# The first feed-forward by token tiles, its rounding constant taken off on the way out of PSUM, and the context keys' norm by a repeated mean

## The chip, the cores and the metric

The program runs on eight cores of one Trainium2 chip, two for each of four batch entries: each core computes the whole first layer for its entry and half of the query rows of the second. The time is the device time of the slowest core in microseconds. A core has five engines with queues of their own: TensorE (PE, with its weight loads PEld), VectorE (DVE), ScalarE (ACT), GpSimd (POOL) and SyncE (SP, transfers here). They work in order and wait for one another through semaphores.

## What is computed

Two layers, each a cross attention and a feed-forward with residuals. The change touches the feed-forward of the first layer (quantised activations and ternary weights) and the norm of the context keys of the second attention:

```
def _activation_quant(x):
    scale = 127.0 / clip(max(abs(x), axis=-1), 1e-05)
    return clip(round(x * scale), -128, 127) / scale
def _weight_quant(w):
    scale = 1.0 / clip(mean(abs(w)), 1e-05)
    return clip(round(w * scale), -1, 1) / scale
_bitlinear = lambda x, w: einsum('bsi,oi->bso', _activation_quant(x), _weight_quant(w))
h = silu(_bitlinear(x, w1)) * _bitlinear(x, w2)      # 256 -> 704
out = _bitlinear(h, w3)                              # 704 -> 256
...
rms_norm = lambda x, w: x * rsqrt(mean(square(x), axis=-1) + 1e-6) * w
k_ctx = rms_norm((h_ctx_kv @ wk_ctx).reshape(B, T, 4, 128), k_norm_w)
```

## The kernel before

The kernel is hand-scheduled. Each stage is a block in which every engine has its own list of instructions; a barrier of all engines stands between blocks. `first_attention` is followed by `first_ffn` (L681), `second_attention` (L910 on) and `second_ffn`. Activations lie as two tiles of 128 tokens (`TB` = 2), 256 features each. PSUM is four `pair` tensors of 1024 f32 columns in the first two blocks.

Two strands run through `first_ffn`. The feed-forward itself: the layer norm (`norm_means`, `norm_roots`, `normalise`, result `xn`), the scale from the largest magnitude, rounding by adding `MAGIC` (1.5 x 2^23) in one VectorE instruction (`q`) and taking it off in the next (`hq`, bf16), transposes, copy to `hqT`, gate products into `G[t]` and up products into `U[t]` for both tiles, Silu on ScalarE, the product `h`, its largest magnitude over both tiles in one reduction, rounding again in two steps (`h`, then `h2`), transposes, copy by ScalarE (`h2T`), the product with `W3`, and residual and statistics for the next norm on VectorE. `keep_warm` puts products of zeros into TensorE's list where it would wait (13 of them behind the up products). The weights were made ternary in the block before.

The context strand makes the keys and values of the second attention that don't depend on the first layer. `context_value` (the second of its products stands at the end of `first_attention`), `context_keys` and ScalarE's squares and copies (`csq`, `crs`); `context_means` gives the mean square of each key as one column, by eight products with one column of 1/128; `context_roots` takes 8 roots for each partition, `diagonals` inverts them and multiplies an identity by each, `context_scales` multiplies a matrix of ones with these diagonals, so that each key's factor stands on every partition, and `context_keys_out` multiplies the keys by it. GpSimd splits values and keys into a high and a low bf16 half in place (`split_in_place`, in `context_gpsimd`), values as soon as they are out, keys behind `context_keys_out`.

The second attention begins with its own norm on VectorE, the five rope tables multiplied by norm weights (L1065), then the low half of the normed input `hT` (L1067), for which TensorE's key products (L1198) wait.

## Time and profile before

| | us |
|---|---|
| median of 3 runs | 210.76 (209.74 to 212.01) |
| profiled execution | 210.25 |
| span of its slowest core (core 4) | 208.5 |
| spans of the eight cores | 204.1 to 208.5 |
| busy on core 4: PE, DVE, ACT, POOL | 183.1, 141.9, 95.7, 91.4 |

A span runs from a core's first instruction to its last. Times in the timelines count from its start. A timeline row merges instructions that follow one another: start, time covered, engine, line, operation, output and inputs by the program's names, partitions x elements, how many, and in brackets how long the engine was idle before and who released it. "PEclk" is the granted TensorE clock as a share of full speed.

### The profile page before, as it was taken

The numbers are of one execution on the slowest core, as the hardware profiler recorded it, in microseconds if no ns is written. First come the engines' busy times: TensorE is split into PE (matmuls) and PEld (weight loads), VectorE is DVE, ScalarE is ACT, GpSimd is POOL, SyncE is SP. The second block draws the span as 40 slices with busy tenths as digits, with TensorE's granted clock in tenths as the row PEclk, the third lists the DMA queues.
The fourth block names the chain that finished last, engine by engine and source line by source line (L and its number), as shares of the span: only waits on it lengthen the run. The fifth ranks groups of instructions, "written<-read, shape, count | busy, mean of one in ns | idle before, by whom it ended". The sixth has DMA issues, their size and how long they took to land. (4 is left out here: it accounts for less than half of the span.)

```text
span 208.5 us, 3868 instructions; the slowest of 8 cores (204.1 to 208.5 us)
## 1 busy us (share of the span) xinstructions
PE 183.1 (88%) x1505; PEld 131.5 (63%) x1515; DVE 141.9 (68%) x316; ACT 95.7 (46%) x195; POOL 91.4 (44%) x105
## 2 busy tenths in 40 slices
PE   6558699999899889569899988999998999999994
PEld 2246466746455643339683466677875889888872
DVE  6379787765993857857996656858564761765673
ACT  2112489946435611513546467564626374322220
POOL 8996247589100300300079999999950000000000
PEclk9788999999999959999996999999999999999999
DMA  5899999980000000049998000000000000000000
GB/s 156 238 303 316 321 274 326 317 286 22 2 3 0 0 0 0 3 120 270 313 306 309 21 3 0 3 0 0 3 0 2 3 3 0 0 3 2 3 0 25
DMA packets 11608, 20.61 MB, mean 99 GB/s; under 512 B 1732, under 2 KB 7494, under 8 KB 11334
## 3 DMA queue, kind: packets, MB, share of 16 engines
q1 hardware_dynamic: 10374, 19.48, 30.3%
q10 hardware_dynamic: 928, 0.79, 1.3%
q0 software_dynamic: 288, 0.10, 0.5%
q8 instruction: 12, 0.20, 0.4%
q14 instruction: 6, 0.05, 0.1%
HBM read 20.33 MB, written 0.13 MB: 98 GB/s over the span
## 5 line engine op out<-in xcount | busy, mean ns | idle before, releaser
L826 POOL TENSOR_TENSOR kv_room<-kv_room 128x512 bf16<-128x512 f32 x6 | 6.6, 1119 | 47.5 <-DVE kv_room L1093 17.0
L1639 PE MATMUL d<-zm,WB 128*128 128x256 bf16 x168 | 19.3, 273 | 0.3 <-DVE zm L1513 0.3
L463 DVE TENSOR_REDUCE NM<-pair 128x2 bf16<-128x512 f32 (+1 forms) x24 | 15.8, 688 | 5.2 <-PE pair L578 3.1
L1639 PEld LDWEIGHTS d<-zm,WB 128*128 128x128 bf16 x168 | 16.3, 98 | 2.3 <-issue 0.5
L1016 ACT ACTIVATE E<-c,bias,rq 128x512 f32<-128x512 f32 x16 | 12.3, 775 | 5.5 <-DVE bias L1108 5.5
L1117 DVE TENSOR_TENSOR ropeT<-c,ropeT 128x512 bf16<-128x512 f32 x16 | 10.7, 685 | 5.6 <-ACT ropeT L1024 5.6
L826 POOL TENSOR_TENSOR WB<-WB 128x448 bf16<-128x448 f32 x16 | 14.3, 945 | 0.0
L1248 PE MATMUL c<-kv_room,QT 128*128 128x512 bf16 x44 | 13.7, 426 | 0.4
L1024 ACT ACTIVATE ropeT<-c 128x512 bf16<-128x512 f32 x16 | 9.2, 599 | 9.4 <-PE c L1260 9.4
L79 ACT ACT_TABLE_LOAD x8 | 10.3, 1283 | 3.4 <-issue 3.3
L1103 DVE TENSOR_REDUCE nm<-c 128x1 f32<-128x512 f32 x16 | 10.6, 682 | 1.5 <-PE c L1249 1.5
L1273 PE MATMUL c<-kv_room,ropeT 128*128 128x128 bf16 x144 | 10.1, 219 | 1.3 <-DVE ropeT L1117 1.2
L1273 PEld LDWEIGHTS c<-kv_room,ropeT 128*128 128x128 bf16 x144 | 8.9, 96 | 2.8 <-DVE ropeT L1117 1.8
L1654 PE MATMUL d<-WQ,WDA 128*128 128x256 bf16 x84 | 10.3, 272 | 0.0
L85 PE MATMUL pair<-warm 128*128 128x512 bf16 x29 | 8.4, 434 | 1.5 <-POOL warm L294 1.3
L1260 PE MATMUL c<-identf,E 128*128 128x128 f32 x64 | 9.1, 273 | 0.0
L388 ACT ACTIVATE kv_room<-pair 128x512 f32<-128x512 f32 x15 | 8.0, 618 | 2.5 <-PE pair L602 2.5
L1654 PEld LDWEIGHTS d<-WQ,WDA 128*128 128x128 bf16 x84 | 8.1, 98 | 1.3 <-DVE WQ L1539 0.2
L826 POOL TENSOR_TENSOR WQ<-WQ 128x4096 bf16<-128x4096 f32 x1 | 7.0, 7018 | 4.0 <-DMA WQ<-WQ_in 4.0
L367 ACT ACTIVATE Qt<-pair,cols 99x512 bf16<-99x512 f32 x8 | 5.6, 707 | 6.1 <-PE pair L534 6.1
L826 POOL TENSOR_TENSOR WO<-WO 128x4096 bf16<-128x4096 f32 x1 | 7.0, 7019 | 3.0 <-DMA WO<-WO_in 3.0
L476 DVE CAST Qt<-pair 2x512 bf16<-2x512 f32 x8 | 5.6, 696 | 3.9 <-PE pair L592 3.8
(308 smaller groups left out, 476.1 us busy)
## 6 DMA issues: line engine op xcount, KB each, us to landing
WB<-WB_in SPq DMA_DIRECT2D x1, 3584.0 KB, 18.0
WQ<-WQ_in SPq DMA_DIRECT2D x1, 2048.0 KB, 16.6
WO<-WO_in SPq DMA_DIRECT2D x1, 2048.0 KB, 21.7
WG<-WG_in SPq DMA_DIRECT2D x1, 1792.0 KB, 15.7
WDA<-WDA_in SPq DMA_DIRECT2D x1, 1792.0 KB, 25.3
raw<-w12T_in SPq DMA_DIRECT2D x1, 1408.0 KB, 14.8
WA<-WA_in SPq DMA_DIRECT2D x1, 1024.0 KB, 24.5
WD<-WD_in SPq DMA_DIRECT2D x1, 896.0 KB, 20.3
```

Source lines behind the costliest of these rows:

```text
L79: act.activation(p.idle[:, :], p.eps[:, 0:1], function)
L463: v.tensor_reduce(out, src, AX.X, ALU.max, negate=True).then_inc(s_fa, 1)
L826: return g.tensor_tensor(half(words, 1), words_f32(words), half(words, 0), ALU.subtract)
L1016: act.activation(E[:, u % 2, h, :], Sb(h)[:, :], ACT.Exp, bias=bias[:, u % 2, h:h + 1], scale=rq[:, 1, REP1 * u + h:REP1 * u + h + 1], acc ...
L1024: act.activation(PTs[:, i % 4, 0, :], turned(u, k)[:, :], ACT.Copy).then_inc(s_phi, 1)
L1103: ch.add(v.tensor_reduce(nm[:, u % 2, h:h + 1], Sb(h)[:, :], AX.X, ALU.max, negate=True))
L1117: v.tensor_tensor(PTs[:, i % 4, 1, :], turned(u, k)[:, :], PTs[:, i % 4, 0, :], ALU.subtract).then_inc(s_plo, 1)
L1248: pe.matmul(Sb(h)[:, :], half(QT[:, REP1 * u + h, :, :], x), half(p.KT[:, u, :, :], y), start=(i == 0), stop=False)
L1260: mm = pe.transpose(turned(u, k)[:, h * P:(h + 1) * P], E[:, u % 2, h, k * P:(k + 1) * P], p.identf[:, :])
L1273: mm = pe.matmul(bank[6][:, h * P:(h + 1) * P], PTs[:, i % 4, x, h * P:(h + 1) * P], half(p.V[:, k, u * HD1:(u + 1) * HD1, :], y), start=( ...
L1639: mm = pe.matmul(lora(m, w), half(p.WB[:, w, t, m * P:(m + 1) * P, :], x), zm[:, y, w, t, :], start=(i == 0), stop=(i == 3 * ET1 - 1))
L1654: mm = pe.matmul(ranks(t), half(p.WDA[:, m, t * P:(t + 1) * P, :], x), HW[:, y, m, :], start=(m == 0 and i == 0), stop=(m == MT1 - 1 and i ...
```

## The change

In `first_ffn` VectorE adds the constant to the activations by tile, TensorE transposes the f32 values with the constant in them, and VectorE takes it off while it copies out of PSUM (`hqT`). Gate and up products signal apart (`s_g`, `s_u`), so that Silu waits for the gate only. h is multiplied, reduced, scaled and rounded tile by tile, in one chain for each, transposed as f32 into `U[t]`, and copied to bf16 by two engines: ScalarE takes the first four of six blocks with a bias of minus the constant, VectorE the last two. The W3 product goes to `G[t]`. (In the list below, removed lines that the kernel above already shows are left out from h on.) Fillers are now 6 ahead of the first transposes, 10 behind the up products, 4 between the tiles' transposes and 6 at the end.

The context strand: the second value product moves from the end of the first attention to the head of `first_ffn`. The mean square is made by two f32 products of 128x512 with the whole matrix of 1/128, which puts it on every partition; ScalarE takes two roots of 128x512 instead of one of 128x8; VectorE inverts them, two reciprocals of 128x512 written where the keys will stand. `diagonals` (for these keys) and `context_scales` fall away. The multiplication by key and norm weight (`context_keys_scale`) and GpSimd's four splits move to the second attention: the multiplications ahead of the rope tables, the splits to the head of GpSimd's list. `crs` now lies in the room of `diag`.

```diff
-    p.csq, p.crs = (p.PT[:, i, 0:2 * CH].rearrange("p (c n) -> p c n", c=2) for i in range(2))
+    p.csq = p.PT[:, 0, 0:2 * CH].rearrange("p (c n) -> p c n", c=2)
+    p.crs = p.diag.rearrange("p c n -> p (c n)").rearrange("p (c n) -> p c n", c=2)
...
-                context_value(p, pe, 1)
...
-        CS = [G[t][:, CH:2 * CH] for t in range(TB)]
-        turned = U[0][:, 512:768].bitcast(BF16)
...
+        turned = [U[1][:, 512 * t:512 * t + KD * P] for t in range(TB)]
+        front = 4
...
-                context_gpsimd(p, g)
+                g.memset(less[:, :], -MAGIC).then_inc(s_less, 1)
...
-                    act.wait_ge(s_a, t + 1)
+                    act.wait_ge(s_g, t + 1)
                     act.activation(sil[:, t, :], G[t][:, 0:HID0], ACT.Silu, scale=sa[:, 0, t:t + 1]).then_inc(s_sil, 1)
+                act.wait_ge(s_less, 1)
                 for t in range(TB):
                     act.wait_ge(s_ht, t + 1)
-                    src = G[t][:, 0:HT0 * 64].bitcast(BF16).rearrange("p (k n) -> p k n", n=P)
-                    act.activation(h2T[:, t, :, :], src, ACT.Copy).then_inc(s_h2T, 1)
+                    act.activation(h2T[:, t, 0:front, :], U[t][:, 0:front * P].rearrange("p (k n) -> p k n", n=P), ACT.Identity, bias=less[:, 0:1]).then_inc(s_front, 1)
...
-                    ch.add(v.tensor_scalar(q[:, t, :], p.xn[:, t, :], qs[:, 0, t:t + 1], MAGIC, ALU.mult, ALU.add))
-                ch.wait()
-                v.tensor_scalar(hq[:, :, :], q[:, :, :], MAGIC + 127.0, MAGIC, ALU.min, ALU.subtract).then_inc(s_hq, 1)
+                    v.tensor_scalar(q[:, t, :], p.xn[:, t, :], qs[:, 0, t:t + 1], MAGIC, ALU.mult, ALU.add).then_inc(s_q, 1)
                 ch.link(v.tensor_scalar(qs[:, 1, :], am[:, :], 1.0 / 127.0, None, ALU.mult))
                 for i in range(2):
                     v.tensor_scalar(sa[:, i, :], qs[:, 1, :], p.mean[:, i:i + 1], None, ALU.mult).then_inc(s_sa, 1)
-                v.wait_ge(s_tr, 1)
-                v.tensor_copy(hqT[:, :, :], turned.rearrange("p (k n) -> p k n", k=KD)).then_inc(s_hqT, 1)
-                s = p.ctx_sems
-                diagonals(p, v, s["rms"], s["inv"], s["diag"], 1)
+                for t in range(TB):
+                    v.wait_ge(s_tr, t + 1)
+                    v.tensor_scalar(hqT[:, :, t * P:(t + 1) * P], turned[t].rearrange("p (k n) -> p k n", k=KD), MAGIC + 127.0, MAGIC, ALU.min, ALU.subtract).then_inc(s_hqT, 1)
+                for i in range(2):
+                    context_keys_out(p, v, i)
                 v.wait_ge(s_sa, 2)
                 for t in range(TB):
+                    peak, inv, up, down = (hm[:, i, t:t + 1] for i in range(4))
                     v.wait_ge(s_sil, t + 1)
...
+                    v.wait_ge(s_u, t + 1)
+                    ch.link(v.scalar_tensor_tensor(h[:, t, :], U[t][:, 0:HID0], sa[:, 1, t:t + 1], sil[:, t, :], ALU.mult, ALU.mult))
+                    ch.link(v.tensor_reduce(peak, h[:, t, :], AX.X, ALU.max, apply_absolute_value=True))
+                    ch.link(v.tensor_scalar(peak, peak, 1e-5, None, ALU.max))
+                    ch.link(v.reciprocal(inv, peak))
+                    ch.link(v.tensor_scalar(up, inv, 127.0, None, ALU.mult))
+                    v.tensor_scalar(h[:, t, :], h[:, t, :], up, MAGIC, ALU.mult, ALU.add).then_inc(s_h2, 1)
+                    ch.add(v.tensor_scalar(down, peak, 1.0 / 127.0, p.mean[:, 2:3], ALU.mult, ALU.mult))
                 for t in range(TB):
...
+                    v.wait_ge(s_ht, t + 1)
+                    v.tensor_scalar(h2T[:, t, front:HT0, :], U[t][:, front * P:HT0 * P].rearrange("p (k n) -> p k n", n=P), MAGIC + 127.0, MAGIC,
+                                    ALU.min, ALU.subtract).then_inc(s_back, 1)
                 ch.wait()
                 for t in range(TB):
...
                     v.wait_ge(s_y, t + 1)
...
+                    v.scalar_tensor_tensor(p.X[:, t, :], G[t][:, 0:D], hm[:, 3, t:t + 1], p.X[:, t, :], ALU.mult, ALU.add).then_inc(s_x, 1)
                     v.wait_ge(s_x, t + 1)
                     ch.add(v.bn_stats(p.ln_stats[:, t, :], p.X[:, t, :]))
...
+                context_value(p, pe, 1)
                 context_keys(p, pe, 1)
                 context_means(p, pe)
-                keep_warm(p, pe, p.pair[3][:, 0:512], 4)
...
                 pe.wait_ge(p.ctx_sems["vout"], TB)
+                keep_warm(p, pe, p.pair[0][:, 512:1024], 6)
                 for t in range(TB):
+                    pe.wait_ge(s_q, t + 1)
+                    for k in range(KD):
+                        mm = pe.transpose(turned[t][:, k * P:(k + 1) * P], q[:, t, k * P:(k + 1) * P], p.identf[:, :])
+                    mm.then_inc(s_tr, 1)
+                pe.wait_ge(p.ctx_sems["rms"], 2)
+
+                def gate_or_up(t, o, dst, done):
+                    for n0, n1 in ((0, 512), (512, HID0)):
+                        for k in range(KD):
+                            mm = pe.matmul(dst[:, n0:n1], hqT[:, k, t * P:(t + 1) * P], p.W12[:, k, o + n0:o + n1], start=(k == 0), stop=(k == KD - 1))
+                    mm.then_inc(done, 1)
+
+                for t in range(TB):
+                    pe.wait_ge(s_hqT, t + 1)
                     if t == 1:
                         pe.wait_ge(p.ctx_sems["rs"], 2)
...
-                    context_scales(p, pe, t, CS[t])
-                keep_warm(p, pe, G[0][:, 0:512], 13)
+                    gate_or_up(t, 0, G[t], s_g)
+                    gate_or_up(t, HID0, U[t], s_u)
+                pe.wait_ge(s_sil, 1)
+                keep_warm(p, pe, G[0][:, 0:512], 10)
                 for t in range(TB):
                     pe.wait_ge(s_h2, t + 1)
                     for k, n in blocks:
...
+                        mm = pe.transpose(U[t][0:n, k * P:(k + 1) * P], h[:, t, k * P:k * P + n], p.identf[:, :])
                     mm.then_inc(s_ht, 1)
+                    if t == 0:
+                        keep_warm(p, pe, G[0][:, 0:512], 4)
                 for t in range(TB):
...
+                    pe.wait_ge(s_front, t + 1)
+                    pe.wait_ge(s_back, t + 1)
                     for k, n in blocks:
...
+                        mm = pe.matmul(G[t][:, 0:D], h2T[0:n, t, k, :], p.W3[0:n, k, :], start=(k == 0), stop=(k == HT0 - 1))
                     mm.then_inc(s_y, 1)
+                keep_warm(p, pe, U[0][:, 0:512], 6)
...
-        for n in range(4):
-            mm = pe.matmul(p.pair[1][:, 4 * c + n:4 * c + n + 1], p.csq[:, c, n * P:(n + 1) * P], p.mean128[:, 0:1], start=True, stop=True)
-    mm.then_inc(p.ctx_sems["ms"], 1)
+        pe.matmul(p.pair[1][:, c * CH:(c + 1) * CH], p.mean128[:, :], p.csq[:, c, :], start=True, stop=True).then_inc(p.ctx_sems["ms"], 1)
 
 
 def context_roots(p, act):
-    act.wait_ge(p.ctx_sems["ms"], 1)
-    act.activation(p.krms[:, 0, :], p.pair[1][:, 0:2 * KV1], ACT.Sqrt, bias=p.eps[:, 2:3]).then_inc(p.ctx_sems["rms"], 1)
+    for c in range(2):
+        act.wait_ge(p.ctx_sems["ms"], c + 1)
+        act.activation(p.csq[:, c, :], p.pair[1][:, c * CH:(c + 1) * CH], ACT.Sqrt, bias=p.eps[:, 2:3]).then_inc(p.ctx_sems["rms"], 1)
...
-def context_scales(p, pe, c, out):
-
-    pe.wait_ge(p.ctx_sems["diag"], 1)
-    pe.matmul(out, p.ones[:, :], p.diag[:, 4 * c:4 * c + 4, :], start=True, stop=True).then_inc(p.ctx_sems["rep"], 1)
-
-
-def context_keys_out(p, v, c, scales):
-    v.wait_ge(p.ctx_sems["rep"], c + 1)
-    v.wait_ge(p.ctx_sems["rs"], c + 1)
-    v.scalar_tensor_tensor(words_f32(p.KT[:, 2 * c:2 * c + 2, 0:T1, :]), p.crs[:, c, :].rearrange("p (g n) -> p g n", g=2),
-                           p.qkw[:, 1:2], scales.rearrange("p (g n) -> p g n", g=2), ALU.mult, ALU.mult).then_inc(p.ctx_sems["kt"], 1)
-
-
-def context_gpsimd(p, g):
-    for t in range(TB):
-        g.wait_ge(p.ctx_sems["vout"], t + 1)
-        split_in_place(g, p.V[:, t, :, :]).then_inc(p.ctx_sems["vlo"], 1)
-    for c in range(2):
-        g.wait_ge(p.ctx_sems["kt"], c + 1)
-        split_in_place(g, p.KT[:, 2 * c:2 * c + 2, 0:T1, :]).then_inc(p.ctx_sems["ktlo"], 1)
+def context_keys_out(p, v, c):
+    v.wait_ge(p.ctx_sems["rms"], c + 1)
+    v.reciprocal(words_f32(p.KT[:, 2 * c:2 * c + 2, 0:T1, :]), p.csq[:, c, :].rearrange("p (g n) -> p g n", g=2)).then_inc(p.ctx_sems["inv"], 1)
+
+
+def context_keys_scale(p, v, c):
+    words = words_f32(p.KT[:, 2 * c:2 * c + 2, 0:T1, :])
+    v.wait_ge(p.ctx_sems["inv"], c + 1)
+    v.scalar_tensor_tensor(words, p.crs[:, c, :].rearrange("p (g n) -> p g n", g=2), p.qkw[:, 1:2], words, ALU.mult, ALU.mult).then_inc(p.ctx_sems["kt"], 1)
...
+                for c in range(2):
+                    g.wait_ge(p.ctx_sems["kt"], c + 1)
+                    split_in_place(g, p.KT[:, 2 * c:2 * c + 2, 0:T1, :]).then_inc(p.ctx_sems["ktlo"], 1)
+                for t in range(TB):
+                    split_in_place(g, p.V[:, t, :, :]).then_inc(p.ctx_sems["vlo"], 1)
...
+                for i in range(2):
+                    context_keys_scale(p, v, i)
```

TensorE around the barrier into `first_ffn`, before (`WVC` the value weights, `CTS` the context, `WKC` the key weights; the branches are the barrier):

```order
L841 MATMUL pair<-WVC,CTS 128x512 x6
L271 UNCONDITIONAL_BRANCH
L777 UNCONDITIONAL_BRANCH
L854 MATMUL pair<-CTS,WKC 128x256 x12
L870 MATMUL pair<-mean,PT 128x1 x8
L85 MATMUL pair<-warm 128x512 x4
L785 MATMUL pair<-identb,hq 128x128 x4
```

and in the changed kernel:

```order
L272 UNCONDITIONAL_BRANCH
L775 UNCONDITIONAL_BRANCH
L845 MATMUL pair<-WVC,CTS 128x512 x6
L858 MATMUL pair<-CTS,WKC 128x256 x12
L873 MATMUL pair<-PT,mean 128x512 x2
L85 MATMUL pair<-warm 128x512 x6
L785 MATMUL pair<-identf,q 128x128 x4
```

The value product has come behind the barrier, eight one-column products have become two of 512 columns, and the transposes read f32.

VectorE in `first_ffn` from the activations' copy on, before (`kv_room` holds the keys and values of the second attention and the diagonals):

```order
L751 COPY hqT<-pair 128x512
L882 RECIPROCAL krms<-krms 128x8
L884 TENSOR_TENSOR kv_room<-identf,krms 128x1024
L757 SCALAR_TENSOR_TENSOR h<-pair,sa,sil 128x704 x2
L759 TENSOR_REDUCE hm<-h 128x2
L760 TENSOR_SCALAR hm<-hm 128x2
L761 RECIPROCAL hm<-hm 128x2
L762 TENSOR_SCALAR hm<-hm 128x2
L764 TENSOR_SCALAR h<-h,hm 128x704 x2
```

and in the changed kernel, to the end of the first tile's chain:

```order
L749 TENSOR_SCALAR hqT<-pair 128x2x128 x2
L893 RECIPROCAL kv_room<-PT 128x2x256 x2
L757 SCALAR_TENSOR_TENSOR h<-pair,sa,sil 128x704
L758 TENSOR_REDUCE hm<-h 128x1
L759 TENSOR_SCALAR hm<-hm 128x1
L760 RECIPROCAL hm<-hm 128x1
L761 TENSOR_SCALAR hm<-hm 128x1
L762 TENSOR_SCALAR h<-h,hm 128x704
L763 TENSOR_SCALAR hm<-hm,mean 128x1
```

The reciprocal of 8 elements and the diagonals have gone, two reciprocals of 512 elements stand ahead of h, and the chain runs for one tile before the next begins.

VectorE at the head of the second attention, from the normed input to the low half `hT`, before:

```order
L109 TENSOR_SCALAR xn<-X,ln_mv,ln_rs 128x256 x2
L1065 TENSOR_SCALAR ropeK<-ropeK,qkw 128x256 x2
L1065 TENSOR_SCALAR ropeQ<-ropeQ,qkw 128x128 x3
L1067 TENSOR_TENSOR hT<-c,hT 128x512
L1071 TENSOR_TENSOR ropeT<-c,ropeK 128x512
```

and in the changed kernel:

```order
L109 TENSOR_SCALAR xn<-X,ln_mv,ln_rs 128x256 x2
L899 SCALAR_TENSOR_TENSOR kv_room<-kv_room,qkw 128x2x256 x2
L1064 TENSOR_SCALAR ropeK<-ropeK,qkw 128x256 x2
L1064 TENSOR_SCALAR ropeQ<-ropeQ,qkw 128x128 x3
L1066 TENSOR_TENSOR hT<-c,hT 128x512
```

The two scalings stand between the normed input and the tables.

## Rows read from the trace of the kernel before

**Rows 1.** The spans of the cores: core 0 and core 4.

```profile
core 0: 206.8 us, clock 0.967
...
core 4: 208.5 us, clock 0.959
```

**Rows 2.** Timeline of core 0, first feed-forward and the end before it.

```profile
68.24 1.51 PE L841 MATMUL pair<-WVC,CTS 128*128 128x512 bf16 x6
...
68.90 0.43 DVE L507 BATCH_NORM_STATS2 ln_stats<-X 128x6 f32<-128x256 f32 x1
...
70.08 1.47 PE L854 MATMUL pair<-CTS,WKC 128*128 128x256 bf16 x12 [0.33 <-PEq L271]
...
71.39 1.90 PE L870 MATMUL pair<-mean,PT 128*128 128x1 f32 x16
...
75.34 0.42 DVE L751 COPY hqT<-pair 128x512 bf16<-128x512 bf16 x1
...
75.82 2.56 PE L796 MATMUL pair<-W,hqT 128*128 128x512 bf16 x16 [0.52 <-DVE hqT L751]
...
78.22 2.23 PE L891 MATMUL pair<-kv_room,ones 128*128 128x512 f32 x4
78.24 2.00 DVE L757 SCALAR_TENSOR_TENSOR h<-pair,sa,sil 128x704 f32<-128x704 f32 x2 [1.11 <-ACT sil L724]
...
80.28 2.97 PE L85 MATMUL pair<-warm 128*128 128x512 bf16 x13
...
80.28 1.62 DVE L759 TENSOR_REDUCE hm<-h 128x2 f32<-128x1408 f32 x1
...
82.54 1.08 DVE L764 TENSOR_SCALAR h<-h,hm 128x704 f32<-128x704 f32 x2
...
84.24 1.19 PE L806 MATMUL pair<-identb,h 128*128 128x128 bf16 x12 [0.99 <-DVE h L767]
...
85.77 1.80 PE L811 MATMUL pair<-W,h2T 128*128 128x256 bf16 x12 [0.34 <-ACT h2T L728]
```

**Rows 3.** Stretches of core 4: length, busy of PE, PEld, DVE, ACT, POOL, PEclk, DMA share, GB/s.

```profile
4.80:7.40 2.60, 0.00 (x0) 0.00 (x0) 2.12 (x6) 0.30 (x2) 2.60 (x9) 1.00 0.73 160
7.40:11.10 3.70, 2.95 (x8) 1.43 (x8) 0.28 (x1) 0.98 (x2) 3.55 (x11) 0.54 0.99 312
...
72.30:79.10 6.80, 5.76 (x20) 3.13 (x22) 3.21 (x8) 1.80 (x4) 0.00 (x0) 0.50 0.00 0
```

**Rows 4.** Groups of VectorE instructions, core 4: busy us, mean ns of one, idle before.

```profile
L470 DVE RECIPROCAL rinv<-pair 128x16 f32<-128x16 f32 x4 | 1.0, 251 | 0.0
...
L882 DVE RECIPROCAL krms<-krms 128x8 f32<-128x8 f32 x2 | 0.4, 194 | 0.0
...
L451 DVE COPY Vaug<-valid 128x16 f32<-128x16 f32 x1 | 0.2, 172 | 0.0
```

**Rows 5.** Timeline of core 0, head of the second attention.

```profile
88.87 0.25 DVE L92 BATCH_NORM_AGGREGATE ln_mv<-ln_stats 128x2 f32<-128x6 f32 x2 [0.32 <-PEq L705]
...
89.68 0.74 DVE L109 TENSOR_SCALAR xn<-X,ln_mv,ln_rs 128x256 f32<-128x256 f32 x2
...
90.34 0.61 DVE L1065 TENSOR_SCALAR ropeK<-ropeK,qkw 128x256 f32<-128x256 f32 x2
...
90.47 0.66 PE L1191 MATMUL c<-identf,xn 128*128 128x128 f32 x4
90.86 0.67 DVE L1065 TENSOR_SCALAR ropeQ<-ropeQ,qkw 128x128 f32<-128x128 f32 x3
...
91.80 0.69 DVE L1067 TENSOR_TENSOR hT<-c,hT 128x512 bf16<-128x512 f32 x1 [0.27 <-ACT hT L988]
...
92.63 2.78 PE L1198 MATMUL c<-hT,WK 128*128 128x256 bf16 x24 [1.50 <-DVE hT L1067]
```

**Rows 6.** Instructions of L109 on core 0, 69 to 73 us: ns shortest/median/longest.

```profile
L109 DVE TENSOR_SCALAR xn<-X,ln_mv,ln_rs x2: 414/800/1185, 70.9 to 71.2; 128x256 f32<-128x256 f32 x2
```

**Rows 7.** Timeline of core 0, GpSimd's splits in the first feed-forward.

```profile
70.07 2.19 POOL L826 TENSOR_TENSOR kv_room<-kv_room 128x512 bf16<-128x512 f32 x2 [17.16 <-POOLq L271]
```

38 lines of the change are left out of this document (3 added, 35 removed).

## Prediction, made before the changed kernel ran

> **What bounds the kernel now.** I read the spans of the cores first. The profiled execution took 210.25 us, its slowest core (core 4) spans 208.5 us, so 1.75 us lie around the span; the runs shown have a median of 210.76. Core 0 spans 206.8 [rows 1]. In the timeline of the stretch that the change rewrites (the first feed-forward, 70.08 to 88.87 us on core 0, 18.79 us) the reader should see that no engine is a bound by its load: TensorE, VectorE and ScalarE hand one another the tile, and each hand-over is on the path [rows 2, 5]. Core 4 pays more in its block because it ran gate and up at half the granted clock: 0.50 over 6.8 us [rows 3]. That loss is core 4's only, so I build the sum on core 0, whose block had full clock, and take the slowest core after to be one like it. Nothing in the stretches shown waits for a transfer, and the work behind them is handed on in the same way, so I let a later start of the second attention pass through to the end in full.
>
> **Barrier.** Before, TensorE ended the first attention with the second context value product (68.24 + 1.51 = 69.75) while VectorE was done at 69.33; the new block opened at 70.08 [rows 2]. The product moves behind the barrier, so the block opens 0.4 us earlier: **-0.4**.
>
> **Block of the first feed-forward.** I count from its opening.
> TensorE's head. Value product 1.3 us (its row's 1.51 with the tail taken off), keys 1.3 (70.08 to 71.39), two f32 products of 128x512 with the repeated mean, priced at the two f32 products of L891, 78.22 to 80.28, 2.06; six filler matmuls at 2.97/13 each, 1.35 [rows 2]. Sum 6.0. The VectorE side needs less: its normalisation loses the delay of the splits (1185 ns instead of 414 for one instruction, [rows 6]), and the scaled activations are ready at about 3.5. So the transposes start at 6.0, where TensorE frees itself. Four f32 transposes take 0.66 [rows 5], the copy of 128x512 out of PSUM 0.42 [rows 2]; by tile that is 0.33 and about 0.42 each (256 elements, PSUM, f32), the second tile's behind the first's: activations ready at 6.85 and 7.3. Gate and up of both tiles are 16 matmuls, 2.56 [rows 2], ended by about 9.6; from the first gate matmul to tile 0's h it was 2.4 before (75.82 to 78.24, Silu included), so that tile 0 could go on at 9.4.
> VectorE then has two **reciprocals of 128x512** before it may touch h. This is the term that decides. The trace has reciprocals of 8 and 16 elements only: 194 and 251 ns, and a copy of 16 elements takes 172 [rows 4]. From 8 to 16 a reciprocal grows by 57 ns, 7.1 ns an element, where a copy grows by one element a cycle (16 to 512 elements: the 687 to 700 ns of a plain 128x512 instruction such as L1067's 0.69, [rows 5]). The row asked for is 512 long: 251 + 496 x 7.1 = 3.8 us. Bounds: from below 0.69, were it streamed like a copy; from above about 4.4, if the growth steepens a little beyond 16, as it seems to do from short to longer ones. I take 4.0 each, since the only two rows in which length can act give 7.1. 
> So VectorE reaches h of tile 0 at 7.3 + 8.0 = 15.3; gate, up and Silu have been done since 9.4, thus splitting their wait in two, and their clock, buy nothing. One tile then costs 0.95 (L757) + 0.9 (a reduce of 704, from 1.62 for 1408) + three small ones at 0.2 + 0.55 (L764) = 3.0 [rows 2]. Tile 0's h is rounded at 18.3, a small one 0.2, tile 1's at 21.5. What the change saves, the rounding off as an instruction of its own and the wait of tile 0 for the reduction over both tiles, is in these figures. Tile 0's transposes and its back half (VectorE, behind tile 1's chain) are hidden under tile 1. Then tile 1: six f32 transposes 1.0 (from 0.66 for four), W3 product of tile 0 0.9 and tile 1 0.9 (1.80 for both, [rows 2]), ended 24.4. ScalarE's and VectorE's parts of tile 1's copy fit under tile 0's product. The block ends as before with X and its statistics, 88.87 - 87.57 = 1.3 behind the last product, or with six more filler matmuls (1.35) plus the 0.33 of the barrier, 1.7: the filler is last. 24.4 + 1.7 = 26.1 against 18.79: **+7.3**. Of this 6.6 are the reciprocals beyond 0.69 each; without them it is +0.7, because TensorE's head and the f32 transposes outweigh the tiling.
>
> **Start of the second attention.** VectorE's order there is xn, five rope tables (0.61 + 0.67), the low half of hT, and TensorE's key product waits for that half [rows 5]. Two instructions of 128x512 come ahead of the tables, 0.7 each; VectorE's slack before hT is 0.27. Lower bound: 1.4 - 0.27 = +1.15. But GpSimd now makes its four splits of the context keys and values in this place, released by the first of these two, 2.19 us for two, 1.04 of work each [rows 7]. Queued behind them on GpSimd are the splits of the new keys, which wait for the whole key product and its rope anyway. The splits touch VectorE. The second xn instruction of the first feed-forward took 1185 ns beside a split instead of 414: it came out just behind the second split, at 72.4 (71.2 + 1.185) against 72.26 [rows 6, 7]. The page SBUF — State Buffer of the Trainium skill (section Who interferes with whom) says that a two-port VectorE instruction, or one with two SBUF inputs, excludes a GpSimd instruction from the shared port pair for its whole length, and the other way round; by that rule the second scaling and all five tables are candidates, and the trace agrees with it at this one place. If each of the first four of them waits a full split, the tables end at about 2.9 + 4.2 + 1.3 = 8.4 behind the block's opening, less the overlap of starts 8.0, against 2.9 before: +5.0. I take **+4.5**, near the upper bound, because the row in hand waited out its split in full. In exchange the splits of the first feed-forward are gone, whose 0.77 us lies in TensorE's head and is worth nothing there.
>
> **Clock.** Two new gaps open on TensorE. Between the ten fillers behind the up product (11.9) and tile 0's rounded h (18.3) it idles 6.4 us, and in the second attention about 5 us ahead of the key product; before, the gaps there were 1.0 and 1.5 [rows 2, 5]. In the trace a gap of 2.6 us without TensorE work is followed by 3.7 us at mean clock 0.54, and a stretch at 0.50 lasted 6.8 us [rows 3]. At the lower level (1.2 GHz) everything on TensorE behind the gap doubles: the transposes, product and fillers after 21.5 (4.2 us) and the keys (2.56). Bounds: 0, if the clock is back before the path comes by, and +6 if it is not at all. I take +1 for the first, where tile 0's transposes and four fillers come first and draw the clock up off the path, and +1.5 for the second: **+2.5**.
>
> **Sum.** 206.8 - 0.4 + 7.3 + 4.5 + 2.5 = 220.7 span, + 1.75 = **222.5 us**, 12.2 above the profile's 210.25 (5.8%); the median of before stands half a microsecond above that profile.
>
> **The rivals.** *Slow reciprocals, mild start of the second attention.* The splits slip between VectorE's instructions (+1.2) and the clock costs 0.5: 206.8 - 0.4 + 7.3 + 1.2 + 0.5 + 1.75 = 217.2. For it: GpSimd's split waits for VectorE too, and only one instruction per split is shown delayed. Against: the full wait of that one.
> *Cheap reciprocals, full contention.* 0.69 each: the block gives +0.7, the start +4.5, the clock +1.5, as only one gap is left: 206.8 - 0.4 + 0.7 + 4.5 + 1.5 + 1.75 = 214.9. For it: no row of this length exists. Against: 194 to 251 ns.
> *Not slower: the reciprocal streams at a copy's rate*, at its place between the activations and h, and nothing else costs more than its lower bound: 206.8 - 0.4 + 0.7 + 1.2 + 1.75 = 210.1. It turns on the price of the reciprocal: each microsecond of it beyond 0.69 counts twice, and with the rest at its lower bounds the result is 1% slower from about 2.0 us each, 3.5 ns an element. The rows give twice that. A gain would come only if the slowest core of before, core 4, with its 2.5 us of low clock in this block, were the typical one; its stretch is then hidden under the reciprocals, but core 0 bounds the result from below.
>
> **How the numbers follow.** Forecast 0.70; mild start 0.17; cheap reciprocals with contention 0.06; not slower 0.05; anything faster 0.02. Within 1% (what a measurement of this kernel can tell from no change) means 208.7 to 212.9. So faster 0.02, within 0.05, slower 0.93. The range: reciprocals of 3.5 to 4.4 move the sum by -1.0 to +0.8, the start by -3.3 to +0.5, the clock by -2.5 to +3.5; 215.0 to 226.5 takes in the mild case and leaves the cheap ones and a clock lost altogether outside, the forecast's own range being 219 to 226.
>
> **What would show it.** The row of the reciprocals: 3.8 to 4.3 us each, between the activations and h; an h of tile 0 that waits for neither Silu nor up; TensorE idle for about 6 us with the clock at 0.5 after it. In the second attention, table and scaling instructions of about 1.2 us instead of 0.35 and a key product about 8 us after the block opened instead of 3.8. The block of the first feed-forward: 26 us. A reciprocal under 2 us breaks the prediction; so would a core 0 that is no longer like the slowest.

## The result, and the profile after

The changed kernel took 222.21 us (median of 4 runs, 220.57 to 222.59), the kernel before 211.23 beside it (4 runs, 209.74 to 212.01). The ratio is 1.054 (95% interval 1.050 to 1.058). In some executions of any kernel here the cores of one die run at a lower granted clock and take some per cent longer; those are left out of every median and ratio from here on. The profiled execution took 222.15 us. Its spans, first and last core:

```profile
core 0: 215.5 us, clock 0.945
...
core 7: 220.3 us, clock 0.930
```

Every core is slower. For the comparison I cut each core's span at three points that both kernels have: the first feed-forward's opening (the first aggregate of the statistics), the second attention's opening (the same instruction there) and its key product (the first matmul of hT with WK). Means over the eight cores, in us; "full clock" is what an undisturbed core shows:

| stretch | before | after | difference |
|---|---|---|---|
| up to the first feed-forward | 68.75 | 68.91 | +0.2 |
| block of the first feed-forward | 19.32 (full clock 18.79) | 24.27 | +5.5 on full clock |
| second attention, opening to key product | 3.76 | 7.88 | +4.1 |
| from there to the end | 114.41 (full clock 114.16) | 116.96 (115.41 to 117.75) | +2.8 on full clock |

The first feed-forward after, in the timeline of core 0 (start, length, engine, line, operation; the rows of before are [rows 2]):

```profile
67.42 0.25 DVE L92 BATCH_NORM_AGGREGATE ln_mv<-ln_stats 128x2 f32<-128x6 f32 x2 [0.33 <-PEq L272]
...
70.08 1.98 PE L873 MATMUL pair<-PT,mean 128*128 128x512 f32 x4
...
71.89 1.46 PE L85 MATMUL pair<-warm 128*128 128x512 bf16 x6
...
73.19 0.60 PE L785 MATMUL pair<-identf,q 128*128 128x128 f32 x4
73.60 0.76 DVE L749 TENSOR_SCALAR hqT<-pair 128x256 bf16<-128x256 f32 x2 [2.18 <-PE pair L785]
...
74.17 2.55 PE L792 MATMUL pair<-W,hqT 128*128 128x512 bf16 x16 [0.39 <-DVE hqT L749]
74.28 6.55 DVE L893 RECIPROCAL kv_room<-PT 128x512 f32<-128x512 f32 x2
75.03 0.85 ACT L723 ACTIVATE sil<-pair,sa 128x704 f32<-128x704 f32 x1 [0.74 <-PE pair L792]
...
80.75 0.85 DVE L757 SCALAR_TENSOR_TENSOR h<-pair,sa,sil 128x704 f32<-128x704 f32 x1
...
83.77 1.54 PE L806 MATMUL pair<-identf,h 128*128 128x128 f32 x6 [4.89 <-DVE h L762]
...
88.03 1.88 PE L814 MATMUL pair<-W,h2T 128*128 128x256 bf16 x12
```

The reader should see that Silu of tile 0 is done at 75.88 while h of tile 0 begins at 80.75, directly behind the two reciprocals, with no bracket of idle time on VectorE; and that TensorE's first transposes of h have stood idle for 4.89 us. The head of the second attention, same core (before: [rows 5]):

```profile
93.07 1.41 DVE L899 SCALAR_TENSOR_TENSOR kv_room<-kv_room,qkw 128x512 f32<-128x512 f32 x2
...
93.90 4.57 POOL L830 TENSOR_TENSOR kv_room<-kv_room 128x512 bf16<-128x512 f32 x4 [26.41 <-DVE kv_room L899]
...
94.39 2.18 DVE L1064 TENSOR_SCALAR ropeK<-ropeK,qkw 128x256 f32<-128x256 f32 x2
96.49 2.25 DVE L1064 TENSOR_SCALAR ropeQ<-ropeQ,qkw 128x128 f32<-128x128 f32 x3
98.66 0.68 DVE L1066 TENSOR_TENSOR hT<-c,hT 128x512 bf16<-128x512 f32 x1
99.49 5.28 PE L1197 MATMUL c<-hT,WK 128*128 128x256 bf16 x24 [5.62 <-DVE hT L1066]
```

The instructions of L1064 one by one (ns shortest/median/longest):

```profile
L1064 DVE TENSOR_SCALAR ropeQ<-ropeQ,qkw x3: 273/1057/1076, 96.5 to 98.5; 128x128 f32<-128x128 f32 x3
L1064 DVE TENSOR_SCALAR ropeK<-ropeK,qkw x2: 1124/1127/1130, 94.4 to 95.4; 128x256 f32<-128x256 f32 x2
```

Four of the five tables took 1057 to 1130 ns; the fifth, when the four splits were over, 273. The clock behind TensorE's two gaps, core 0 (columns as in [rows 3]; PEclk is the number ahead of the last two):

```profile
78.88:83.77 4.89, 0.00 (x0) 0.00 (x0) 4.72 (x9) 0.00 (x0) 0.00 (x0) 0.72 0.00 0
83.77:87.80 4.03, 4.03 (x15) 2.60 (x16) 3.33 (x9) 0.69 (x1) 0.00 (x0) 0.50 0.00 0
...
93.87:99.49 5.62, 0.00 (x1) 0.03 (x2) 5.47 (x7) 0.60 (x1) 4.57 (x4) 0.87 0.94 246
99.49:104.77 5.28, 5.28 (x26) 3.78 (x27) 1.77 (x3) 0.60 (x1) 0.00 (x0) 0.50 0.99 289
```

The granted clock is 1.00 up to either gap, falls within it and is 0.50 (1.2 GHz) behind it, for the first 4.03 us of work behind the first gap and for the whole key product behind the second. The key product's 24 matmuls take 5.28 us instead of the 2.78 of [rows 5].

### The profile page after: what moved, and what is told of

It is laid out like the page before. It is cut to its first block and busy times, and to the rows that moved or that the text cites. A ratio compares the mean times of both kernels' runs of the same rounds, so it can differ in the third digit from the quotient of the medians.

```text
span 220.3 us, 3873 instructions; the slowest of 8 cores (215.5 to 220.3 us)
## 1 busy us (share of the span) xinstructions
PE 189.1 (86%) x1508; PEld 134.4 (61%) x1508; DVE 148.5 (67%) x321; ACT 96.7 (44%) x196; POOL 91.6 (42%) x106
## 5 line engine op out<-in xcount | busy, mean ns | idle before, releaser
L830 POOL TENSOR_TENSOR kv_room<-kv_room 128x512 bf16<-128x512 f32 x6 | 7.1, 1204 | 40.8 <-DVE kv_room L899 26.5
L1247 PE MATMUL c<-kv_room,QT 128*128 128x512 bf16 x48 | 14.6, 423 | 0.1
L85 PE MATMUL pair<-warm 128*128 128x512 bf16 x40 | 12.6, 462 | 1.3 <-POOL warm L295 1.3
L1197 PE MATMUL c<-hT,WK 128*128 128x256 bf16 x24 | 5.3, 415 | 5.6 <-DVE hT L1066 5.6
L85 PEld LDWEIGHTS pair<-warm 128*128 128x128 bf16 x40 | 4.2, 113 | 6.9 <-issue 3.4
```

Source lines behind the costliest of these rows:

```text
L85: pe.matmul(out, p.warm[:, 0:P], p.warm[:, :], start=True, stop=True)
L830: return g.tensor_tensor(half(words, 1), words_f32(words), half(words, 0), ALU.subtract)
L1247: pe.matmul(Sb(h)[:, :], half(QT[:, REP1 * u + h, :, :], x), half(p.KT[:, u, :, :], y), start=(i == 0), stop=False)
```

## The experiments

Each was run beside the kernel before, whose median was 210.9 us beside numbers 1 to 4, 210.6 beside 5 to 8 and 210.5 beside the last two. "Block", "start" and "rest" are the stretches of the table above, means over the cores. Numbers 1 to 6 and 8 ask how much of the 11 us belongs to the reciprocals, to the contention and to the clock; 7, 9 and 10 try for a version faster than both kernels.

**1. GpSimd's four splits behind the key product's input.** Scalings and tables stay where the change puts them.

```diff
             def _(g):
+                g.wait_ge(s_hlo, 1)
                 for c in range(2):
                     g.wait_ge(p.ctx_sems["kt"], c + 1)
```

> The changed kernel with one wait added: GpSimd makes its four splits of the context keys and values only when the low half of hT is done. Theory (the splits hold up VectorE's table instructions, the scalings cost only their own time): from the opening of the second attention to the key product 4.9 us (3.76 before, plus 1.15 for the scalings) instead of 7.88, the five table instructions back at 0.35 and 0.22 us each; the gap on TensorE falls to 2.6 us, the clock holds, and the rest of the program takes 114 to 115 us instead of 117.0. Total 5 us less, about 217. Rival 1 (the tables are slow for another reason, such as the transfers that start there): 7.9 us stay. Rival 2 (the longer rest has nothing to do with the gap ahead of it): the rest stays at 117, total 3 us less.

Measured: 214.57 us, ratio 1.021 (1.013 to 1.028). Start 4.73, rest 114.22, block 24.51. Core 0:

```profile
96.71 0.61 DVE L1065 TENSOR_SCALAR ropeK<-ropeK,qkw 128x256 f32<-128x256 f32 x2
97.23 0.67 DVE L1065 TENSOR_SCALAR ropeQ<-ropeQ,qkw 128x128 f32<-128x128 f32 x3
97.82 0.68 DVE L1067 TENSOR_TENSOR hT<-c,hT 128x512 bf16<-128x512 f32 x1
98.59 4.04 POOL L830 TENSOR_TENSOR kv_room<-kv_room 128x512 bf16<-128x512 f32 x4 [29.04 <-DVE hT L1067]
98.65 2.78 PE L1198 MATMUL c<-hT,WK 128*128 128x256 bf16 x24 [2.47 <-DVE hT L1067]
```

The tables are back to their lengths of [rows 5], so 3.15 of the start's 4.12 us are the contention with the splits and 0.97 the two scalings. The gap ahead of the key product shrinks to 2.47, the product is back at 2.78, and the rest is that of the kernel before: the clock's 2.7 us behind this gap go with the gap. The splits themselves, a microsecond each, cost nothing here. The median gained 7.6 us where I expected about 5; the mean span gained 5.9. The slowest core of after (core 7) had a rest of 117.57, above the mean of 116.96, and it also opened late, at 70.58; here no core opens later than 69.48.

**2. The two scalings behind hT, and the splits with them.**

```diff
-                for i in range(2):
-                    context_keys_scale(p, v, i)
                 for table, w in ((CK, 1), (SK, 1), (CQ, 0), (SQ, 0), (SQ2, 2)):
...
                 v.tensor_tensor(hT[:, 1, :, :], bank[0][:, :].rearrange("p (k n) -> p k n", k=KD), hT[:, 0, :, :], ALU.subtract).then_inc(s_hlo, 1)
+                for i in range(2):
+                    context_keys_scale(p, v, i)
```

> The changed kernel with the two scalings of the context keys (and so the splits that they release) moved behind the low half of hT on VectorE, where it waited 2.35 us for the key product before. Theory: opening to key product 3.8 us as before the change, rest 114.4, total 6 to 6.5 us less, about 216. Rival (VectorE's wait is not free, or the splits now hold up the rope of the new keys instead): the rest grows by 1 us or more against the one with splits behind.

Measured: 214.27 us, ratio 1.018 (1.010 to 1.026). Start 3.76, to the hundredth that of before, rest 114.79. The start's last microsecond came back, but 0.6 of it went into the rest, less than the 1 us of the rival but by its mechanism. The medians of numbers 1 and 2 don't separate, and the 216 expected was too high. Core 0:

```profile
96.48 4.48 POOL L830 TENSOR_TENSOR kv_room<-kv_room 128x512 bf16<-128x512 f32 x4 [29.21 <-DVE kv_room L899]
...
98.09 0.69 DVE L1070 TENSOR_TENSOR ropeT<-c,ropeK 128x512 f32<-128x512 f32 x1 [1.03 <-ACT room L988]
...
100.26 1.24 DVE L1075 TENSOR_TENSOR ropeT<-ropeT 128x512 f32<-128x512 f32 x1
```

The splits start only after the first scaling and last to 100.96, so that the addition of the rope terms (two SBUF inputs) meets the last of them: 1.24 instead of 0.69.

**3. A copy in place of the reciprocal.** What this leaves out is told in its expectation.

```diff
-    v.reciprocal(words_f32(p.KT[:, 2 * c:2 * c + 2, 0:T1, :]), p.csq[:, c, :].rearrange("p (g n) -> p g n", g=2)).then_inc(p.ctx_sems["inv"], 1)
+    v.tensor_copy(words_f32(p.KT[:, 2 * c:2 * c + 2, 0:T1, :]), p.csq[:, c, :].rearrange("p (g n) -> p g n", g=2)).then_inc(p.ctx_sems["inv"], 1)
```

> The changed kernel with each of the two reciprocals of 128x512 replaced by a copy of the same operands; the context keys are then multiplied by the root instead of its inverse, which leaves that part of the computation out. Theory (3.32 us each lie on the path): h of tile 0 starts when Silu is done, 4.8 us earlier, not 5.8, because Silu ends last then; block 24.2 to about 19.2 us, no gap on TensorE there; total 5 us less, about 217. Rival (part of the reciprocals lies beside something else that must be waited for): 3 us less or fewer.

Measured: 214.21 us, ratio 1.018 (1.012 to 1.025). Block 19.07 on every core, start 7.88, rest 115.55. Core 0:

```profile
76.68 0.75 DVE L893 COPY kv_room<-PT 128x512 f32<-128x512 f32 x2
...
78.38 0.95 DVE L757 SCALAR_TENSOR_TENSOR h<-pair,sa,sil 128x704 f32<-128x704 f32 x1 [0.95 <-ACT sil L723]
```

h of tile 0 waits for Silu again. Everything else in the new block together costs 0.3 us over the 18.79 of before (I had put it at 0.7), and the two reciprocals 5.2 of its 5.5, their gap's clock included. With the first gap gone, the second alone costs the rest 1.4 us; with both it was 2.8. That share, which the expectation did not have, is part of why the median fell by 8.0 us and not by 5.

**4. Filler matmuls through both gaps.** Nothing on VectorE or GpSimd is touched, so both gaps stay as waits and only the clock changes.

```diff
-                keep_warm(p, pe, G[0][:, 0:512], 10)
+                keep_warm(p, pe, G[0][:, 0:512], 29)
...
                         mm = pe.transpose(bank[0][:, k * S + t * P:k * S + (t + 1) * P], p.xn[:, t, k * P:(k + 1) * P], p.identf[:, :])
                 mm.then_inc(s_tr, 1)
+                keep_warm(p, pe, bank[7][:, :], 23)
```

> The changed kernel with 19 more products of zeros behind the up products (29 instead of 10) and 23 more behind the transposes at the head of the second attention: the two gaps on TensorE are filled and nothing else changes. Theory (the gaps cost granted clock afterwards): the transposes of h and the key products run at full clock, the block of the first feed-forward is 0.3 us shorter, the rest of the program 114.3 instead of 117.0 us; total 2.5 to 3 us less, about 219.3. Rival (the rest is longer because transfers and GpSimd meet it in another place): no change in the rest, total within 0.5 us.

Measured: 217.53 us, ratio 1.035 (1.025 to 1.046). Block 23.73 on all eight cores (24.27 without fillers), start 7.88 as before them, rest 114.16. The clock of core 0 in the two places that are gaps in the changed kernel:

```profile
79.00:84.00 5.00, 5.00 (x25) 2.17 (x23) 4.92 (x4) 0.00 (x0) 0.00 (x0) 1.00 0.00 0
...
93.00:99.00 6.00, 6.00 (x31) 2.84 (x29) 5.92 (x9) 0.61 (x2) 4.28 (x4) 1.00 0.90 228
```

The clock alone cost 0.5 us in the block and 2.8 in the rest, and filler matmuls bring it back although the wait itself is as long as it was. The median fell by 4.7 us where I expected 2.5 to 3; the two stretches account for 3.3 of that, and the mean opening (68.35 instead of 68.91) for 0.6.

**5 and 6. The two parts of the change, each alone.** Number 5 has the new context strand (repeated mean, reciprocals, scalings and splits in the second attention) with the first feed-forward of before. Number 6 has the feed-forward by tiles with the context strand of before (diagonal and broadcast product, splits by GpSimd in the first feed-forward). The edits are the halves of the change's own diff.

> The kernel before with the context part of the change alone: repeated mean, two reciprocals of 512 ahead of h, the value product behind the barrier, scalings and splits at the head of the second attention; the feed-forward itself is that of before (both tiles in one chain, bf16 transposes). Theory: this part holds all of the loss. Block 24.0 us (reciprocals from 6.8 to 13.4 behind the opening, then the 10.6 us that lay between the first h and the end before), opening to key product 7.88, rest 116 to 117; total as with the whole change, about 222. Rival (the tiling is what costs): under 217.

> The changed kernel with the context part of before put back (one-column means, one reciprocal of 8, diagonals, scales by products, value product at the end of the first attention, splits in the first feed-forward). Theory: the tile chains and the constant taken off out of PSUM gain a little by themselves once VectorE is free for tile 0: h of tile 0 starts at about 7 us and the block ends 10.5 us later, 17.5 to 18 us against 18.80; opening to key product 3.76, rest 114.2; total 0.5 to 1 us under the kernel before. Rival (f32 transposes and the serial chain of tile 1 eat it, as the 19.07 us of the copies' run suggest): within 0.3 us or slower.

Measured: the context part alone 221.07 us, ratio 1.048 (1.041 to 1.055), block 24.52 (24.0 expected), start 7.88, rest 116.42; the whole loss is in it. The tile part alone 207.54 us, ratio 0.983 (0.974 to 0.993), with a block of 17.95 on all cores where an undisturbed core of before has 18.79. That is 0.84 us of real gain, as expected. The median gained more, 3.0 us. On no core of this profile did the block lose clock, as it does on cores 4 and 7 of before (21.33 and 20.47); whether the tile order brings that or the draw of the runs, these runs don't settle. In the whole change hardly anything of this gain shows (24.27 against number 5's 24.52): h waits for the reciprocals, whether Silu comes early or not. Nor would it be left with cheap reciprocals, as number 3's block of 19.07 shows. TensorE's row of gate and up says why, here core 0 of number 6:

```profile
74.34 2.33 PE L795 MATMUL pair<-W,hqT 128*128 128x512 bf16 x15 [0.67 <-DVE hqT L751]
```

The block opens at 68.87 there, so that gate starts 5.47 us behind the opening. In the changed kernel it is 6.75 (67.42 to 74.17, above), since its TensorE first makes the value product, the f32 means and two more fillers.

**7. Both parts' good sides in one version.** Tile order and the old scales by product; the second value product and its copy in the middle of the block instead of ahead of it, GpSimd's splits released by the rounded activations, and most fillers taken out. Against number 6, without the lines that hand the product another place in PSUM and move its waits:

```diff
-                context_value(p, pe, 1)
...
+                g.wait_ge(s_q, TB)
                 context_gpsimd(p, g)
...
-                keep_warm(p, pe, p.pair[1][:, 512:1024], 4)
...
                     context_scales(p, pe, t, CS[t])
+                    if t == 0:
+                        context_value(p, pe, 1, G[0][:, 0:CH])
-                keep_warm(p, pe, G[0][:, 0:512], 10)
+                keep_warm(p, pe, G[1][:, 0:512], 1)
...
-                        keep_warm(p, pe, G[0][:, 0:512], 4)
+                        keep_warm(p, pe, G[1][:, 0:512], 5)
...
-                keep_warm(p, pe, U[0][:, 0:512], 6)
```

> Tile part alone, with what the runs so far suggest: GpSimd's value splits wait until the activations are scaled (so that the norm loses the 0.77 us that a split cost it), the second value product stands behind the up products in place of fillers, 6 fillers instead of 14 there and between the tiles, none at the end. Theory: activations scaled at 3.3 us, first gate product at 4.2 (5.74 before), h of tile 0 at about 6.1, block 16.0 to 16.5 us against 18.80, opening 0.4 earlier, nothing else changed; total 2.5 to 3 us under the kernel before, about 208.5. Rival (the norm is not what is waited for, but TensorE's keys and means): block 17.5.

Measured: 211.72 us, ratio 1.005 (1.002 to 1.008): a miss of 3 us, and no faster than before. Core 4, which kept the clock, has a block of 17.97, a start of 3.77 and a rest of 114.14; the others 18.84 to 20.07, up to 5.17, and up to 115.50. Core 2, around gate and up:

```profile
72.87:74.77 1.90, 0.63 (x5) 0.45 (x6) 1.86 (x6) 1.62 (x3) 1.04 (x1) 0.67 0.00 0
74.77:79.50 4.73, 4.73 (x17) 2.48 (x18) 3.50 (x6) 1.70 (x2) 0.00 (x0) 0.50 0.00 0
```

and what stood ahead of it there:

```profile
73.13 1.16 DVE L748 TENSOR_SCALAR sa<-qs,mean 128x2 f32<-128x2 f32 x2
...
74.77 4.85 PE L794 MATMUL pair<-W,hqT 128*128 128x512 bf16 x16 [1.24 <-DVE hqT L751]
```

The first split fell on the first of two instructions of 2 elements each (1.16 us for both, 0.36 without a split), the turned activations came 0.8 later, TensorE had a hole of 1.24, and gate and up ran at 0.50. The hole need not be the cause. On core 5 the clock fell ahead of it, while TensorE made the transposes without a pause:

```profile
71.36:72.29 0.93, 0.93 (x4) 0.53 (x4) 0.89 (x3) 0.91 (x2) 0.73 (x1) 0.60 0.00 0
```

Even on the core with a full clock the order brought nothing over number 6 (17.97 against 17.95), in part because of what it gave to the split.

**8. Reciprocals of other sizes.** The two reciprocals of 128x512 cut into pieces of 32, 96, 128 and 256 elements a partition; nothing is left out.

> The changed kernel with each reciprocal of 512 elements made in four pieces of 32, 96, 128 and 256. Theory (a fixed part and about 6.2 ns an element, from 251 ns at 16 and 3318 at 512): 350, 745, 943 and 1735 ns. Rival (the growth steepens from short to long ones, as I had assumed from 8 and 16): below these at 32 and 96.

Measured: 220.55 us (one execution), a block of 24.35. Groups of instructions on the slowest core (busy, mean ns of one):

```profile
L894 DVE RECIPROCAL kv_room<-PT 128x256 f32<-128x256 f32 x2 | 3.4, 1694 | 0.0
L894 DVE RECIPROCAL kv_room<-PT 128x128 f32<-128x128 f32 x2 | 1.8, 894 | 0.0
L894 DVE RECIPROCAL kv_room<-PT 128x96 f32<-128x96 f32 x2 | 1.4, 694 | 0.0
...
L894 DVE RECIPROCAL kv_room<-PT 128x32 f32<-128x32 f32 x2 | 0.6, 318 | 0.0
```

From 96 to 128 elements and from 128 to 256 it grows by 6.25 ns an element, from 256 to 512 by 6.3 (3317 ns in the changed kernel). The shorter of the two pieces of 32 took 293 ns, from where it is 6.3 to 96 as well. So the growth is straight from 32 on, as the theory had it, and all four lie 32 to 51 ns below its figures. The rival, a growth that steepens, isn't borne out.

**9. Tile part with the splits behind.** Number 6 and number 1's move together. Against number 6, first in the first feed-forward and then in the second attention:

```diff
-                context_gpsimd(p, g)
...
+                g.wait_ge(s_hlo, 1)
+                context_gpsimd(p, g)
                 for cc in range(2):
                     g.wait_ge(s_kt, cc + 1)
```

> The tile part alone, with GpSimd's four context splits moved from the first feed-forward to behind the h.T correction of the second attention, where the run with the splits behind showed them to cost nothing. In the tile part alone the two value splits lie on the norm at the head of the first feed-forward (L109 x2 1.52 us instead of 0.74). Theory: the block loses that 0.78, so about 17.2 us instead of 17.95, the start of the second attention stays near 3.8 and the rest at 114.2 us: 0.8 us under the tile part alone in the spans, some 207 us in the median. Rival: the clock. GpSimd's work does not keep TensorE busy, and the filler matmuls stay, so no fall is expected; if one of the other cores shows half the clock in gate and up (4.8 us instead of 2.55), the block is 19 us or more and the time that of the kernel before.

Measured: 207.59 us, ratio 0.987 (0.983 to 0.991). Block 17.62 on all cores (18.79 before), start 3.76, rest 114.14. The norm is free of the splits, but only 0.33 of the 0.78 us show, and the block of 17.2 expected did not come. Core 6:

```profile
72.41 0.74 DVE L109 TENSOR_SCALAR xn<-X,ln_mv,ln_rs 128x256 f32<-128x256 f32 x2
...
74.51 0.62 DVE L744 TENSOR_SCALAR q<-xn,qs 128x256 f32<-128x256 f32 x2
74.67 1.02 PE L85 MATMUL pair<-warm 128*128 128x512 bf16 x4
...
75.53 0.60 PE L787 MATMUL pair<-identf,q 128*128 128x128 f32 x4
```

Tile 0's q is ready soon after 74.82, and the transposes start at 75.53, behind the four fillers: TensorE's head is the next limit, as it was in the changed kernel. The rest shows that four microseconds of splits behind hT are hidden in this kernel too. Against number 6 the medians don't separate; the stretches do.

**10. Number 7 with its holes filled.** Against number 7:

```diff
-                g.wait_ge(s_q, TB)
+                g.wait_ge(s_hqT, TB)
...
+                keep_warm(p, pe, p.pair[1][:, 512:1024], 2)
                 pe.wait_ge(p.ctx_sems["rms"], 1)
...
-                keep_warm(p, pe, G[1][:, 0:512], 1)
+                keep_warm(p, pe, G[1][:, 0:512], 4)
...
+                keep_warm(p, pe, U[0][:, 0:512], 6)
```

> The combined version that came out no faster, changed in its gaps only: six filler matmuls back at the end of the block, two behind the first transposes (the hole of 1.24 us ahead of gate and up), four instead of one behind the scale rows, and the value splits released by the turned input instead of by q, so that they leave the two sa instructions alone (1.16 us beside a split there, 0.36 without). Theory: that version lost because its seven cores ran gate and up at half the clock (4.85 us for what takes 2.55) after such holes; with them filled every core has a block of 17.2 us (its one core at the full clock 17.97, less the 0.8 of the sa instructions), a start of 3.8 and a rest of 114.2, and the time is about 207 us. Rival: the order itself is bad (the value product and its copy in the middle of the block); then the block stays near 19.5 us with gate and up at 2.55, and the time near that of the kernel before.

Measured: 207.51 us, ratio 0.989 (0.985 to 0.993), clear of number 7's interval. Start 3.76 and rest 114.21, so what number 7 lost there is back. The block is 17.67 on three cores (0, 3 and 7) and 18.7 on the other five, where the clock still falls, though the hole ahead of gate and up is filled. Core 6:

```profile
70.00:72.40 2.40, 2.27 (x21) 2.15 (x19) 2.23 (x8) 1.18 (x3) 0.00 (x0) 1.00 0.00 0
72.40:73.60 1.20, 1.13 (x6) 0.69 (x7) 1.17 (x6) 1.18 (x2) 0.00 (x0) 0.80 0.00 0
73.60:75.60 2.00, 1.81 (x6) 0.91 (x7) 1.97 (x3) 0.99 (x3) 1.04 (x1) 0.50 0.00 0
```

The theory, full clock and 17.2 on every core, holds in part: three cores kept the clock where one did before, and start and rest are back. Four things were changed at once, so which of them did it is not shown. What still lowers the clock on five cores is open: TensorE was busy for 2.27 of the 2.40 us ahead of the fall. Numbers 7 and 10 leave TensorE idle for 1.25 us at the block's opening; in numbers 6 and 9, with the value product ahead of the barrier, it is 0.33 and no core loses the clock there; I did not try that product back in its place here.

## Why the prediction was right

The time, 222.2 us, lies 0.3 from the 222.5 forecast, and the mechanism is the forecast's and not a rival's. But several terms were not of the right size, and it is luck that their errors cancel so nearly.

**Bound and where the time goes.** Right. No engine's load mattered, and a later start of the second attention passed through to the end in full: numbers 1 and 4 have the same rest as before, 114.2, whatever ends ahead of it.

**Barrier, -0.4.** In its place it is there: VectorE waits 0.33 us at the barrier (the bracket of the row at 67.42), where it waited 0.75 before (from 69.33 to 70.08, [rows 2]), on core 0 and on every other. In the openings it can't be seen, 68.91 against 68.75 in the mean, since they differ from core to core by 3 us in either kernel.

**Block, +7.3.** It was +5.4 on core 0 and +5.5 in the mean, and 0.5 of that is clock, for which the prediction had a term of its own; +4.9 without it. The mis-sized step is the reciprocal: 3.32 us each, where I took 4.0. That is 1.4 of the 2.4; 0.4 more is TensorE's head and the turned activations (VectorE begins the reciprocals 6.86 us after the opening, not 7.3), the remainder small pieces of the tile chain and of the transposes at full clock. The sum of 3.8 from 7.1 ns an element was itself high. It hangs on a difference of 57 ns between two short rows [rows 4]. At 6.25 ns an element 8 elements are 50 ns; the 7 left over, taken 62 times for 496 elements, make 0.4 us. That one of the two rows reads PSUM is not the reason, since 16 elements out of SBUF take as long:

```profile
L1130 DVE RECIPROCAL rq<-rq 128x16 f32<-128x16 f32 x1 | 0.3, 253 | 0.6 <-ACT rq L1007 0.6
```

Steepening the growth to 4.0 us went the wrong way. The estimate of 4.3 us from the Trainium skill (VectorE: DVE Perf Modes, Walkthrough: the 8-slice pipeline in each mode, First, the fixed hardware budget) is further off: 6.25 ns an element is what the runs show, against the estimate of 8.3 worked out from the page. The range's lower end for this term, 3.5 each, did not reach 3.32 either, and two of the signs named, reciprocals of 3.8 to 4.3 us and a block of 26, did not come. The sum also had a slip where the reciprocals are cheap: h would then start with Silu's end, at 9.4, and not at 8.7, so by its own figures that block was +1.4 and not +0.7. Number 3 measured +0.3, with Silu done about 1 us sooner (8.46 behind the opening in the changed kernel). Both rivals with cheap reciprocals fall by the 3.32 us of the row itself. That everything hangs on this instruction, that it lies between the activations and h, that Silu and up wait unused, and that the tiles gain nothing under it are shown by number 3 (5.2 of 5.5 us) and number 6 (the gain that would be there without it).

**Start of the second attention, +4.5.** It was +4.1, of which 1.0 is the scalings (lower bound 1.15) and 3.15 the splits. The alternation was the right picture, and four instructions waited a split each, as forecast, but they were four of the five tables. The second scaling, 746 ns like the first, did not wait. It had begun 0.16 us ahead of the first split, and there it was the split that took longer, 1482 ns instead of 1.04 us:

```profile
L899 DVE SCALAR_TENSOR_TENSOR kv_room<-kv_room,qkw x2: 746/746/746, 93.1 to 93.7; 128x512 f32<-128x512 f32 x2
...
L830 POOL TENSOR_TENSOR kv_room<-kv_room x4: 1038/1086/1482, 93.9 to 97.4; 128x512 bf16<-128x512 f32 x4
```

The rival of a mild start is refuted: number 1 takes away the splits alone, and 3.15 us go. That matches the exclusive lock told in the Trainium skill (SBUF — State Buffer, Who interferes with whom). A table that needs a third of a microsecond by itself (0.61 us for two, [rows 5]) takes about a split's length, 1.06 to 1.13 us, and the four splits take 4.57 us instead of number 1's 4.04.

**Clock, +2.5.** It was 3.3: 0.5 in the block, 2.8 behind the second gap, against 1 and 1.5. The first gap was 4.9 us and not 6.4, as the reciprocals were shorter. The mis-sized part is the second. The key product was taken as 2.56 us, where [rows 5] has 2.78, and its growth to 5.28 does not pass through in full: core 0's rest is 1.84 us longer, its product 2.50. But five cores of after (1, 2, 3, 5 and 7) have a rest near 117.6 and lose the clock a second time, which the sum did not have. Core 1:

```profile
112.00:116.00 4.00, 4.00 (x50) 4.00 (x49) 3.90 (x6) 1.44 (x4) 3.49 (x3) 1.00 0.53 186
116.00:120.00 4.00, 3.86 (x16) 1.67 (x16) 2.20 (x6) 2.84 (x5) 3.49 (x3) 0.70 0.01 2
```

With the first gap gone (number 3) all cores have 115.4 to 115.7, near the 1.5 of the sum. Why a second fall comes only where both gaps are, and there on some cores only, is open.

**The base.** The sum had the slowest core after as one like core 0, 206.8 + 13.9 = 220.7. It was core 7, with 220.3. Set against core 0 of before, it opens 0.5 us later, where the sum had -0.4 (its granted clock was 0.51 from 9 to 23 us, long before either gap); its block is 5.5 longer, where the sum had 7.3 and 1 for the clock; its start 4.1, where it had 4.5; its rest 3.4, where it had 1.5. So the sum was 2.8 and 0.4 us too high in two places and 0.9 and 1.9 too low in two others. This is why 222.5 is so near. In the mean over the cores the change adds 11.8 us.

## What to carry to other kernels

Before an instruction such as the reciprocal is moved from a narrow operand (8 values a partition here, then spread by a product on TensorE) to the full row, price it by the element: 6.25 ns each here, where the copy in its place took 0.75 us for all 1,024 of them, and ask whether it stands between a result and those who wait for it. Put GpSimd's in-place splits where VectorE has long operations out of PSUM or nothing urgent, never beside short SBUF-to-SBUF instructions that a product waits for; moving one wait gave back 5.9 us of the mean span here. And take a filler matmul out only with the granted clock of every core in view: number 7 took most of them out and came out 3 us above what was expected, and with fillers put back and the split released later it was 4 us faster (number 10).

## What the runs showed of the hardware beyond what I expected

- Reciprocals of 32, 96, 128, 256 and 512 elements a partition take 318, 694, 894, 1694 and 3317 ns.
- A split by GpSimd holds up even a VectorE instruction of 2 elements a partition: 1.16 us for two instead of 0.36 (number 7). It doesn't hold up those that read PSUM: beside number 2's splits L1070 took 0.69 us as before.
- In the one place where a VectorE instruction with two inputs in SBUF had begun ahead of a split, the split waited: it took 1.48 us instead of 1.04, and the second scaling its 0.75.
- A hole of 1.24 us ahead of gate and up left core 4 of number 7 at full clock (its product took 2.55 us), while the seven others, with holes of 0.89 to 1.24 us in the same place, lost the clock. On core 5 it fell ahead of the hole, and in number 10 with no hole right ahead. The same list of instructions loses the clock on some cores of one execution and not on others.
